# Experts in the order of their load, each place with its own number of slots

### What does this kernel compute?

```python
x = x + gnn(layernorm(x), edge_index, W, b)
h = layernorm(x) @ lin0_w + lin0_b
h = silu(h @ w1 + b1) * (h @ w2 + b2)
# mixture of experts
scores = softmax(h @ gate_w.T)
topv, topi = top_k(scores, 4); topv = topv / topv.sum(-1)
combine = zeros(t, 8).at[arange(t)[:, None], topi].set(topv)
g = silu(einsum('td,edh->eth', h, exp_w1)); u = einsum('td,edh->eth', h, exp_w3)
yexp = einsum('eth,ehd->etd', g * u, exp_w2)
h = einsum('te,etd->td', combine, yexp) + silu(h @ sh_w1) * (h @ sh_w3) @ sh_w2
h = h @ lin1_w + lin1_b
x = x + silu(h @ w1b + b1b) * (h @ w2b + b2b)
```

### Which lines change?

VectorE ranks the experts by their number of tokens. The experts are then run in that order, and place r has WIDTHS[r] slots; the last places are narrower. TensorE's units use that width in place of CAP. The stream is loaded in the new order, so SyncE waits for the ranking (order_ready) before the first expert's weights and reads each expert's number from it. The one-hot keys and result rows are renumbered by place. GpSimd sets eight more small constants at the start. The other operations of an expert (copies, products, transposes, gathers, saves) keep their 344 columns or slots.

```diff
+WIDTHS = (CAP, 332, 328, 324, 316, 312, 304, 296)
...
-OV_ROUNDS = -(-(T - CAP) // OV_SLOTS)
+OV_ROUNDS = -(-(T - WIDTHS[-1]) // OV_SLOTS)
...
-            with sp.Fori(1, UNITS // RING) as g:
+
+            def load_four(done, first):
                 for s in range(RING):
-
-                    sp.wait_ge(hi_split, g * RING + (s + 1 - RING))
-                    sp.wait_ge(lo_split, g * RING + (s + 1 - RING))
+                    sp.wait_ge(hi_split, done + (s + 1 - RING))
+                    sp.wait_ge(lo_split, done + (s + 1 - RING))
                     sp.dma_start(raw[:, s, :],
-                                 stream[bass.ds(g * RING + s, 1), :, :].rearrange("u p n -> (u p) n")
+                                 stream[bass.ds(first + s, 1), :, :].rearrange("u p n -> (u p) n")
                                  ).then_inc(raw_loaded[s], 16)
+
+            with sp.Fori(1, U_EXP // RING) as g:
+                load_four(g * RING, g * RING)
+            sp.wait_ge(order_ready, 1)
+            with sp.Fori(0, EXPERTS) as r:
+                expert = sp.value_load(order_i[0:1, bass.ds(r, 1)], min_val=0, max_val=EXPERTS - 1)
+                with sp.Fori(0, UNITS_EXPERT // RING) as g:
+                    load_four(r * UNITS_EXPERT + g * RING + U_EXP, expert * UNITS_EXPERT + g * RING + U_EXP)
+            with sp.Fori(U_SHB // RING, UNITS // RING) as g:
+                load_four(g * RING, g * RING)
...
             pool.memset(slot_tok[:, :], 0).then_inc(const_ready, 1)
+            for r in range(EXPERTS):
+                pool.memset(place_last[:, r:r + 1], float(WIDTHS[r] - 1)).then_inc(const_ready, 1)
...
-            dve.wait_ge(const_ready, 6)
+            dve.wait_ge(const_ready, 6 + EXPERTS)
...
+            def route_places():
                 dve.wait_ge(slots_done, 1)
...
+                link(dve.tensor_copy(count[0:TT, :], acc[0:TT, TPB + 1, NT * EXPERTS:(NT + 1) * EXPERTS]))
...
+                dve.tensor_tensor(above, other, own, ALU.is_gt)
+                link(dve.tensor_tensor(level, other, own, ALU.is_equal))
+                link(dve.tensor_tensor(level, level, lower[0:TT], ALU.mult))
+                link(dve.tensor_tensor(above, above, level, ALU.add))
+                link(dve.tensor_reduce(place[0:TT, :], above, AX.X, ALU.add))
...
+                dve.tensor_copy(order_i[0:TT, :], order_f[0:TT, :]).then_inc(order_ready, 1)
...
+                link(dve.tensor_reduce(pslot[0:TT, :, :], cmp_gt[0:TT], AX.X, ALU.add))
...
+                link(dve.tensor_tensor(order_f[0:TT, :], count[0:TT, :], own_last[0:TT, :], ALU.subtract))
+                link(dve.tensor_reduce(most[0:TT, :], order_f[0:TT, :], AX.X, ALU.max))
+                link(dve.tensor_scalar(most[0:TT, :], most[0:TT, :], float(CAP - 1), None, ALU.add))
...
                 if m == 2:
-                    route_slots()
+                    route_places()
                     slot_onehots(0)
+                    route_rows()
...
-            pe.wait_ge(const_ready, 6)
+            pe.wait_ge(const_ready, 6 + EXPERTS)
...
-                    unit(base, j, e_hi, e_lo, (j % 4,), CAP, in_ready if j == 0 else None)
+                    unit(base, j, e_hi, e_lo, (j % 4,), WIDTHS[e], in_ready if j == 0 else None)
...
-                    unit(base, UNITS_UP + m, g_hi, g_lo, (m % 4,), CAP, hidden_ready if m == 0 else None)
+                    unit(base, UNITS_UP + m, g_hi, g_lo, (m % 4,), WIDTHS[e], hidden_ready if m == 0 else None)
```

More of the change, by code:

```diff
@@ L106, in build @@
         tok_id = sb("tok_id", [P, NT], f16)
+        count = sb("count", [P, EXPERTS], f32)
+        place = sb("place", [P, EXPERTS], f32)
+        sel = sb("sel", [P, EXPERTS, EXPERTS], f32)
+        order_f = sb("order_f", [P, EXPERTS], f32)
+        order_i = sb("order_i", [P, EXPERTS], i32)
+        place_last = sb("place_last", [P, EXPERTS], f32)
+        own_last = sb("own_last", [P, EXPERTS], f32)
+        own_base = sb("own_base", [P, EXPERTS], f32)
+        pslot = sb("pslot", [P, NT, EXPERTS], f32)
         slot_tok = sb("slot_tok", [P, EXPERTS * 3], u32)
@@ L259, in build @@
         routed = sem("routed")
+        order_ready = sem("order_ready")
         oh_ready = sem("oh_ready")
@@ L620, in _ @@
                         n = c * EXPERTS + e
+                        own = act.value_load(order_i[0:1, bass.ds(e, 1)], min_val=0, max_val=EXPERTS - 1)
                         def load_unit(j, count):
-                            act.dma_start(ov_raw, stream[bass.ds(e * UNITS_EXPERT + U_EXP + j, 1), :, :]
+                            act.dma_start(ov_raw, stream[bass.ds(own * UNITS_EXPERT + U_EXP + j, 1), :, :]
                                           .rearrange("u p n -> (u p) n")).then_inc(ov_loaded, 16)
@@ L906, in picks, with pos_in_expert @@
                         link(dve.tensor_reduce(to[0:TT, k, :], pick[0:TT, :, :], AX.X, ALU.add))
-            def route_slots():
-                dve.wait_ge(slots_done, 1)
[L910 to L915, removed]
-                link(dve.tensor_scalar(slot[0:TT, :, :], slot[0:TT, :, :], -1.0, None, ALU.add))
+            def pos_in_expert():
+                return acc[0:TT, TPB + 1, 0:NT * EXPERTS].rearrange("p (i e) -> p i e", e=EXPERTS)
@@ new lines, in over_rows @@
+            def over_rows(ap):
+                return ap.unsqueeze(1).to_broadcast([TT, NT, EXPERTS])
+            def route_places():
+                dve.wait_ge(slots_done, 1)
+                link(dve.tensor_copy(count[0:TT, :], acc[0:TT, TPB + 1, NT * EXPERTS:(NT + 1) * EXPERTS]))
+                sq = [TT, EXPERTS, EXPERTS]
+                other = count[0:TT, :].unsqueeze(1).to_broadcast(sq)
+                own = count[0:TT, :].unsqueeze(2).to_broadcast(sq)
+                above, level = cmp_gt[0:TT, 0], cmp_eq[0:TT, 0]
+                dve.tensor_tensor(above, other, own, ALU.is_gt)
[3 more added lines that the diff above has]
+                link(dve.tensor_reduce(place[0:TT, :], above, AX.X, ALU.add))
+                link(dve.tensor_tensor(sel[0:TT], iota[0:TT, 0:EXPERTS].unsqueeze(2).to_broadcast(sq),
+                                       place[0:TT, :].unsqueeze(1).to_broadcast(sq), ALU.is_equal))
+                dve.scalar_tensor_tensor(out=slot[0:TT, :, :], in0=pos_in_expert(), scalar=1.0,
+                                         in1=mask[0:TT, :, :], op0=ALU.add, op1=ALU.mult)
+                link(dve.tensor_tensor(level, sel[0:TT], iota[0:TT, 0:EXPERTS].unsqueeze(1).to_broadcast(sq),
+                                       ALU.mult))
+                dve.tensor_reduce(order_f[0:TT, :], level, AX.X, ALU.add)
+                link(dve.tensor_scalar(slot[0:TT, :, :], slot[0:TT, :, :], -1.0, None, ALU.add))
+                dve.tensor_copy(order_i[0:TT, :], order_f[0:TT, :]).then_inc(order_ready, 1)
+                four = [TT, NT, EXPERTS, EXPERTS]
+                link(dve.tensor_tensor(cmp_gt[0:TT], slot[0:TT, :, :].unsqueeze(2).to_broadcast(four),
+                                       sel[0:TT].unsqueeze(1).to_broadcast(four), ALU.mult))
+                link(dve.tensor_reduce(pslot[0:TT, :, :], cmp_gt[0:TT], AX.X, ALU.add))
@@ new lines, in route_rows @@
+            def route_rows():
+                pos = pos_in_expert()
+                sq = [TT, EXPERTS, EXPERTS]
+                level = cmp_eq[0:TT, 0]
+                link(dve.tensor_tensor(level, sel[0:TT].rearrange("p r e -> p e r"),
+                                       place_last[0:TT, :].unsqueeze(1).to_broadcast(sq), ALU.mult))
+                dve.tensor_scalar(own_base[0:TT, :], place[0:TT, :], float(CAP), None, ALU.mult)
+                link(dve.tensor_reduce(own_last[0:TT, :], level, AX.X, ALU.add))
+                link(dve.tensor_tensor(order_f[0:TT, :], count[0:TT, :], own_last[0:TT, :], ALU.subtract))
+                link(dve.tensor_reduce(most[0:TT, :], order_f[0:TT, :], AX.X, ALU.max))
+                link(dve.tensor_scalar(most[0:TT, :], most[0:TT, :], float(CAP - 1), None, ALU.add))
+                dve.tensor_copy(most_i[0:TT, :], most[0:TT, :])
@@ L922, in route_slots @@
                                        col1[0:TT, :].unsqueeze(2).to_broadcast([TT, NT, EXPERTS]), ALU.mult))
[L923 to L928, removed]
+                dve.tensor_tensor(ykey[0:TT, :, :], pos, over_rows(own_last[0:TT, :]), ALU.min)
+                link(dve.tensor_tensor(lg[0:TT, :, :], pos, over_rows(own_last[0:TT, :]), ALU.is_le))
+                dve.tensor_tensor(ykey[0:TT, :, :], ykey[0:TT, :, :], over_rows(own_base[0:TT, :]), ALU.add)
+                link(dve.tensor_tensor(lg[0:TT, :, :], lg[0:TT, :, :], score[0:TT, :, :], ALU.mult))
                 picks(ykey, lg, top_row, top_w)
@@ L937, in slot_onehots @@
                         last = dve.tensor_scalar(onehot[0:TT, e, i, :], iota[0:TT, 0:CAP],
-                                                 slot[0:TT, i, 2 * q + e:2 * q + e + 1], None, ALU.is_equal)
```

(12 more changed lines are left out.)

### Where does the old version spend its time?

The page is one execution under the profiler, slowest core; times in us unless marked ns, Lnnn a source line. Parts: engine busy times, 40 slices in busy tenths (PEclk is TensorE's granted clock), DMA queues, the critical chain, the costliest instruction groups (busy, mean ns, idle before and its releaser), DMA issues.

```text
span 1714.9 us, 28302 instructions
## 1 busy us (share of the span) xinstructions
PE 1666.2 (97%) x11147; PEld 1655.5 (97%) x11147; DVE 472.9 (28%) x931; ACT 515.4 (30%) x711; POOL 784.1 (46%) x388
## 2 busy tenths in 40 slices
PE   8789889999999999999999999999999899999997
PEld 7689889999999999999999999999999899999997
DVE  8932331111520012323141322323111135221011
ACT  3221122221222334343333434343333222222210
POOL 2001323332353465757666665757666466333330
PEclk9969989999999999999999999999999999999999
DMA  5011232223232344646455554646454467234221
GB/s 148 1 68 42 62 121 75 74 74 121 64 107 74 109 145 125 200 131 193 136 183 148 168 161 129 195 134 190 136 161 140 134 171 217 74 90 118 74 74 37
DMA packets 63422, 206.09 MB, mean 120 GB/s; under 512 B 12173, under 2 KB 13423, under 8 KB 63318
## 3 DMA queue, kind: packets, MB, share of 16 engines
q1 hardware_dynamic: 43658, 157.87, 31.0%
q0 software_dynamic: 14976, 32.81, 6.2%
q10 hardware_dynamic: 4684, 13.84, 2.2%
HBM read 185.52 MB, written 18.95 MB: 119 GB/s over the span
## 4 chain that ended last, share of the span: by engine, by line
PE 95%; DVE 4%; issue 1%; ACT 0%; DMA 0%; DVEq 0%; ACTq 0%; SPq 0%
PE acc L1172 88%; PE acc L1147 2%; PE acc L1159 1%; PE acc L1363 1%; PE acc L1342 1%; PE acc L1220 1%; DVE yrow L686 1%; DVE yrow L687 1%; PE acc L1411 0%; DVE silu L715 0%; PE acc L1325 0%; DVE gath L713 0%; DVE gath L719 0%; DVE silu L707 0%; DVE act_a L817 0%
## 5 line engine op out<-in xcount | busy, mean ns | idle before, releaser
L362 POOL TENSOR_TENSOR w_lo<-raw,w_hi 128x1024 fp32r<-128x1024 f32 x296 | 714.6, 2420 | 834.9 <-ACT w_hi L354 829.5
L1172 PE MATMUL acc<-act_b,w_hi 128*128 128x314 f32 (+1 forms) x2816 | 583.1, 315 | 0.0
L1172 PE MATMUL acc<-act_x,w_hi 128*128 128x344 f32 x2048 | 485.3, 320 | 0.5 <-ACT rows L589 0.5
L1172 PEld LDWEIGHTS acc<-act_b,w_hi 128*128 128x128 f32 x2816 | 455.1, 189 | 0.0
L1172 PE MATMUL acc<-act_b,w_lo 128*128 128x314 f32 (+1 forms) x1408 | 368.3, 313 | 0.0
L1172 PEld LDWEIGHTS acc<-act_x,w_hi 128*128 128x128 f32 x2048 | 352.9, 188 | 0.7 <-ACT rows L589 0.7
L354 ACT ACTIVATE w_hi<-raw 128x1024 fp32r<-128x1024 f32 x296 | 310.8, 1050 | 73.2 <-DMA raw<-stream_dram 27.9
L1172 PE MATMUL acc<-act_x,w_lo 128*128 128x344 f32 x1024 | 326.8, 319 | 0.0
L1172 PE MATMUL acc<-act_a,w_hi 128*128 128x314 f32 x1536 | 288.9, 310 | 6.0 <-issue 4.4
L1172 PEld LDWEIGHTS acc<-act_a,w_hi 128*128 128x128 f32 x1536 | 241.7, 190 | 6.5 <-issue 4.7
L1172 PEld LDWEIGHTS acc<-act_b,w_lo 128*128 128x128 f32 x1408 | 246.1, 189 | 0.0
(11 more groups left out here) (162 smaller groups left out, 898.7 us busy)
## 6 DMA issues: line engine op xcount, KB each, us to landing
raw<-stream_dram SPq DMA_DIRECT2D x296, 512.0 KB, 3.7
y_dram<-yrow POOLq DMA_DIRECT2D x16, 512.0 KB, 4.1
rows<-x_dram ACTq DMA_DIRECT2D x2, 2500.0 KB
y_dram<-yrow POOLq DMA_DIRECT2D x8, 352.0 KB, 4.9
rows<-x_dram SPq DMA_DIRECT2D x1, 2500.0 KB
x_dram<-rows ACTq DMA_DIRECT2D x1, 2500.0 KB
h_rows_dram<-rows ACTq DMA_DIRECT2D x1, 2500.0 KB
out_dram<-rows ACTq DMA_DIRECT2D x1, 1250.0 KB
```

The lines of the kernel that those rows point to most:

```text
L362: nc.gpsimd.tensor_tensor(w_lo[:, s, :], raw[:, s, :], w_hi[:, s, :].bitcast(f32), ALU.subtract).then_inc(lo_split, 1)
L1172: ins = pe.matmul(o, w, xs_[h], start=(first and w is hi and xs_ is x_hi), stop=(last and w is lo))
```

### How fast was the old version?

| what | value |
|---|---|
| median of 3 runs | 1718.73 us (1714.22 to 1718.87) |
| profiled execution | 1716.52 us, span 1714.9 us |
| granted TensorE clock | 0.981 of full speed over the span |
| PE busy / POOL / ACT / DVE | 1666.2 / 784.1 / 515.4 / 472.9 us |
| chain that ended last | PE 95%, of which line 1172 (the unit's matmuls) 88% |
| matmuls of line 1172 over act_x at 344 columns | 2048 with w_hi and 1024 with w_lo |

### What was expected?

The prediction took TensorE to set the pace throughout the experts. From 1718.7 us it took 45 for narrower matmuls and added 4 for new waits and 1 for constants: 1679 us, range 1670 to 1689.

### Did it help?

New time over old: 0.9708, so faster.

| what | before | after |
|---|---|---|
| median | 1718.8 us (1714.22 to 1719.65, 4 runs) | 1667.49 us (1667.15 to 1668.99, 4 runs) |
| ratio after to before | | 0.9708, 95% interval 0.969 to 0.9726 |
| profiled execution, span | 1716.52, 1714.9 us | 1667.15, 1665.5 us |
| PE / POOL / ACT / DVE busy | 1666.2 / 784.1 / 515.4 / 472.9 us | 1613.5 / 785.9 / 515.5 / 484.9 us |
| first product of the first expert | at 593.95 us | at 592.40 us |

The kernel became faster by 51.3 us in the medians, 49.4 us in the two profiled spans. Of the 49.4 us, 47.84 lie in the stretch of the eight experts and 1.55 ahead of it; behind it nothing changed. VectorE is busy 12 us longer, 9.1 of them in the experts' subtraction (99.7 us after, 90.6 before). The page after has PE at 93% of the chain that ended last, and a little GpSimd in it.

A forecast was written before the change was run, and what follows sets the result against it.

The forecast's parts named there:

- What sets the end: In the experts: TensorE sets the pace throughout, so narrower matmuls shorten the path that sets the end, by 45 us.
- The price of a column: Expert matmuls: 0.40 ns a column, carried on to 296 columns; 196 columns in 576 matmuls each remove 45 us.
- What is given back: Start of experts two to seven: TensorE's sixth unit waits for VectorE's second product, delayed beside GpSimd's low parts; about 4 us lost.
- The constants: Before TensorE's start, where it already waited 2.8 us: eight more constants cost an estimated 1 us.
- The ranking: Beside the first shared half, where TensorE did not wait for the routing: the ranking adds nothing to the sum.
- The other side: More tokens than slots at a place: overflow path runs three rounds of eight experts, 4400 us or above; slower chance 0.04.

### Why was the prediction wrong in one term of its sum and in the path of another?

The prediction said 1679 us, with a range from 1670 to 1689; the kernel took 1667.49 us. The direction and the limiting engine were right. The size of the main term was not, and the wait behind a small term was another than it said.

- **What sets the end: right.** It said that TensorE paces the experts and that narrower matmuls go straight to the end. With the new order of the experts but all places 344 columns wide, the kernel took 1714.92 us, not to be told from before, and the stretch of the eight experts took 781.35 us, as before. With the widths it took 733.51 us. The narrower matmuls are the main cause of the measured gain.
- **The price of a column: wrong, and the step that failed.** It took 0.40 ns a column from two points, 344 columns in the experts and 314 in the dense stage, 157.9 and 145.8 ns a matmul, and got 45 us. The pairs of the changed kernel shrank by 51.5 us in all, 0.456 ns for each column taken away; between 344 and 256 columns the slope is 0.446 ns. The error is the second point: an expert that was given 314 columns took 7.00 us a pair too, as dear as the 7.007 us of 320 columns and dearer than the 6.935 us of 316. The line through 344 and 296 columns would have 6.933 us there. An excess of 0.067 us a pair is 1.4 ns a matmul, little beside 145.8 but over a tenth of the 12.1 ns that the slope was made of. Neither the two halves of the dense stage nor the place of its rows was needed to explain it: the expert has one bank and other rows, and showed the same 7.00 us. With 51.5 us in place of 45 the prediction's sum would have been 1672 us, inside the range.
- **What is given back: right in size, wrong in the wait.** It said that GpSimd, late after save and gathers, makes four low parts in a row and so holds VectorE's second product, until TensorE, now earlier, has to wait for that product before its sixth unit: 4 us in the second to seventh expert, nothing in the last. GpSimd's lateness is the cause: without the gathers of the third to eighth expert the pairs came out even and the stretch became 3.4 us shorter. But TensorE waited for GpSimd itself, for the first of the four low parts, before its fourth unit: at 304 columns that part ended at 1146.81 us, TensorE went on at 1146.96, and VectorE's second product began only at 1154.17. The sixth unit needs only the first product. The six experts lost 3.0 us so, and 0.6 us more went behind the last one, where TensorE's pause grew from 4.43 to 5.36 us for a reason that stays open. That 4 us came near 3.6 was in part luck. VectorE's subtraction took 9.69 us beside GpSimd's four and 0.52 us alone, at no cost to TensorE in these experts. By the Trainium skill's GPSIMD Engine Reference, section Specifications, GpSimd shares its SBUF interfaces with VectorE, with contention when a VectorE instruction has two SBUF inputs; the trace agrees, as the subtraction has two such inputs.
- **The constants: too dear.** It gave 1 us for eight more constants ahead of TensorE's start; TensorE's wait for the last one went from 2.8 to 3.1 us. In the trace the first expert started 1.55 us earlier, not later. Over the traces of the changed kernel and its variants that start lies between 591.9 and 597.1 us, against 594.0 in the one of before, so that no gain or loss of the start-up is shown. The start-up and the spread of the runs of before (1710.2 to 1720.04 us in 13 later ones, median 1716.83) are large enough to make up the rest between 1672 and 1667.5 us.
- **The ranking: right.** It said that the ranking of the experts runs beside the first shared half at no cost. VectorE's fourth product there did come late, at 468.89 us, with the engine busy until then. But from the third product (450.11) to the fifth (480.37) it is 30.26 us, where before it was 30.39 (451.54 to 481.93), and the profile lists no new wait of TensorE there.
- **The other side** (a place with more tokens than slots, 4400 us or more) did not come: no run took such a time.

The Trainium skill, TensorE: Matmul & The Clock Gate, section "Wait — 56ns, not 53.3ns?", puts back-to-back matmuls at N / 2.4 GHz + 2.5 ns, in a part whose example is of bf16 matmuls. By it 48 columns are 20.0 ns. The float matmuls here differ: at the granted clock of 1.00, the 2.4 GHz level, 48 columns from 344 to 296 were worth 21.4 ns, and 344 columns took 157.8 ns, where that rule gives 145.8.

### What carries over to other kernels?

A price per column, row or byte that is to be multiplied by a hundred thousand wants more than two points that lie close together: one point off by 1% put this slope off by about a tenth. When the pacing engine gets faster, look for the results of other engines that came just in time, and read from the kernel's waits which unit needs which result: here the low part for the fourth unit was late, and not the product that stood out in the trace by a 9 us delay. And judge such small effects by the stretch that they act in; two whole executions here differ by more in the start-up alone.

### What was not expected of the hardware?

- The time of a float matmul does not follow its columns evenly. In us a pair of 48: 340 and 336 columns 7.438 and 7.427, 332 and 330 columns 7.307 and 7.305, 320 and 314 columns 7.007 and 7.000, but 316 columns 6.935 and 318 columns 7.053. With the rows 346 elements apart instead of 344, 316 columns took 7.000 and 304 took 6.680 instead of 6.735.
- Four GpSimd subtractions in a row (9.48 us) let a VectorE subtraction of 0.52 us end only with them, after 9.69 us, which delayed VectorE's next product and not TensorE.
